# A new order of instructions, PSUM banks and probability buffers for a two-layer graph attention kernel

## What was changed

All five tables, `PLACE` and `TURN_PLACE` get other entries. Products, sizes and `IDLE_PRODUCTS` stay. Some small steps also change their engine (`w_hi 0 1` from ScalarE to VectorE, `w_lo 0 0` and `o_lo 2` from GpSimd to VectorE, and some `scale`, `clip`, `split_hi` and `value` evictions between ScalarE and VectorE or GpSimd). The VectorE step `fcol` gets the name `fcol_keep`, and a TensorE step in the bank of a `spread_a` waits for the later of two readers by position. The core of the diff, with the lines of TensorE's table at the start and the end of the kernel:

```diff
 TENSOR = {
-    "keep_clock 0": (0,),
-    "spread_a 2": (1,),
+    "keep_clock 1": (0,),
+    "spread_a 3": (1,),
     "spread_a 1": (2,),
...
     "turn_x m1": (5, None, None, None),
-    "keep_clock 1": (6,),
+    "keep_clock 0": (6,),
     "whole 0 1": (7,),
     "turn_x m0": (8, None, None, None),
     "whole 1 1": (9,),
-    "whole 0 0": (10,),
-    "fcol": (11, None, None, None),
-    "row h2": (12, 41, 53, 71),
-    "row h1": (13, 26, 46, 75),
-    "row h3": (14, 27, 55, 74),
-    "row h0": (15, 33, 48, 70),
-    "turn_x": (None, 16, 24, 52),
+    "fcol": (10, None, None, None),
+    "whole 0 0": (11,),
+    "row h3": (12, 27, 47, 80),
+    "row h2": (13, 42, 56, 72),
+    "row h1": (14, 29, 46, 71),
+    "turn_x": (None, 15, 24, 54),
+    "row h0": (16, 30, 50, 73),
     "whole 1 0": (17,),
...
-    "row last": (116, 118, 130, 134),
+    "row last": (114, 118, 129, 135),
...
-    "turn last": (123, 124, 135, None),
-    "attend last": (126, 128, 137, None),
-    "turn_x1 m0": (None, None, None, 129),
+    "turn last": (122, 124, 134, None),
+    "attend last": (125, 128, 136, None),
+    "turn_x1 m0": (None, None, None, 130),
     "turn_x1 m1": (None, None, None, 131),
-    "keep_clock 2": (136,),
+    "turn last m0": (None, None, None, 137),
     "turn last m1": (None, None, None, 138),
-    "turn last m0": (None, None, None, 139),
+    "attend last m0": (None, None, None, 139),
     "attend last m1": (None, None, None, 140),
-    "attend last m0": (None, None, None, 141),
+    "keep_clock 2": (141,),
 }
...
 SCALAR = {
...
-    "scores last": (162, 165, 175, 179),
+    "scores last": (153, 157, 166, 172),
...
-    "turn_hi last": (170, 171, 180, None),
+    "turn_hi last": (161, 163, 171, None),
...
 VECTOR = {
...
-    "last_result": (233, 238, 244, None),
+    "last_result": (252, 250, 255, None),
...
 PLACE = {
-    "keep_clock 0": (0,),
-    "spread_a 2": (0,),
-    "spread_a 1": (1,),
+    "keep_clock 1": (0,),
+    "spread_a 3": (0,),
+    "spread_a 1": (2,),
...
 TURN_PLACE = {
-    "h0": (1, 1, 1, 0),
-    "h1": (0, 0, 0, 1),
-    "h2": (0, 0, 1, 0),
-    "h3": (1, 1, 0, 0),
+    "h0": (0, 0, 0, 1),
+    "h1": (1, 0, 0, 0),
+    "h2": (1, 1, 1, 1),
+    "h3": (0, 1, 0, 1),
 }
...
-                return [(head_folded, folded_at[f"fold_heads {rest} {K - 1}", 0])] if what == "spread_a" else []
+                return [(head_folded, max(folded_at[f"fold_heads {rest} {k}", 0] for k in range(K)))] if what == "spread_a" else []
```

More of the change, by code:

```diff
@@ L60 @@
[L60 to L73, removed]
@@ L74 @@
-    "turn_x1": (105, 107, 122, None),
+    "fcol": (10, None, None, None),
[5 more added lines that the diff above has]
+    "row h0": (16, 30, 50, 73),
+    "whole 1 0": (17,),
+    "values 3": (None, 18, 40, 66),
+    "values 5": (None, 19, 35, 62),
+    "values 1": (None, 20, 49, 61),
+    "values 4": (None, 21, 37, 67),
+    "turn h2": (22, 53, 64, 86),
+    "values 2": (None, 23, 41, 63),
@@ new lines @@
+    "turn h3": (25, 39, 77, 90),
+    "attend h2": (26, 58, 74, 94),
+    "turn h1": (28, 38, 60, 91),
+    "attend h3": (31, 43, 82, 97),
+    "values 0": (None, 32, 44, 59),
+    "turn h0": (33, 48, 70, 79),
+    "attend h1": (34, 45, 69, 95),
+    "attend h0": (36, 57, 75, 83),
+    "merge 0": (51, 78, 87, 101),
+    "merge 1": (52, 76, 88, 102),
+    "row merge": (55, 84, 92, 104),
+    "turn merge": (65, 89, 98, None),
+    "attend merge": (68, 93, 100, None),
+    "ffn_up": (81, 96, 103, None),
@@ L75 @@
+    "ffn_down": (85, 99, 106, None),
+    "turn_x1": (105, 107, 123, None),
     "turn merge m0": (None, None, None, 108),
-    "last_values 0": (109, 115, 125, 132),
-    "last_values 1": (110, 114, 127, 133),
+    "last_values 1": (109, 115, 126, 133),
+    "last_values 0": (110, 116, 127, 132),
     "turn merge m1": (None, None, None, 111),
@@ L106 @@
[L106 to L146, removed]
@@ L159 @@
-    "elu_exps merge m1": (None, None, None, 159),
-    "scores last": (162, 165, 175, 179),
[L161 to L164, removed]
-    "turn_hi last": (170, 171, 180, None),
-    "x1_keep m0": (None, None, None, 174),
-    "turn_hi last m1": (None, None, None, 182),
+    "scores h3": (8, 29, 53, 104),
+    "x_hi": (None, 9, 22, 66),
+    "scores h1": (10, 28, 52, 93),
@@ new lines @@
+    "scores h2": (11, 48, 68, 91),
+    "exps h1": (12, 31, 63, 115),
+    "exps h2": (13, 58, 71, 99),
+    "scores h0": (14, 37, 56, 92),
+    "exps h3": (15, 32, 84, 108),
+    "whole_keep 1 0": (16,),
+    "value_hi 3": (None, 17, 44, 81),
+    "value_hi 4": (None, 18, 45, 85),
+    "turn_hi h2": (19, 65, 79, 116),
+    "value_hi 2": (None, 20, 46, 82),
+    "value_hi 5": (None, 21, 39, 77),
+    "turn_hi h3": (23, 41, 100, 127),
+    "exps h0": (24, 40, 78, 98),
+    "elu_exps h2": (25, 75, 96, 128),
@@ new lines @@
+    "turn_hi h1": (26, 42, 76, 122),
+    "value_hi 1": (None, 27, 54, 74),
+    "elu_exps h3": (30, 60, 110, 133),
+    "turn_hi h0": (33, 62, 90, 103),
+    "elu_exps h1": (34, 55, 94, 129),
+    "clip h1": (35, 59, 95, 130),
+    "value_hi 0": (None, 36, 57, 72),
+    "scale h3": (None, 38, None, 114),
+    "elu_exps h0": (43, 69, 97, 112),
+    "split_hi h3": (47, None, 113, None),
+    "scale h0": (None, 49, None, None),
+    "split_hi h2": (50, 87, None, 132),
+    "split_hi h0": (51, None, 107, 134),
@@ new lines @@
+    "merge_keep 0": (61, 106, 119, 139),
+    "merge_keep 1": (64, 101, 120, 140),
+    "scores merge": (67, 109, 123, 142),
+    "clip h0": (None, 70, None, 125),
+    "exps merge": (73, 117, 126, 143),
+    "turn_hi merge": (80, 121, 135, None),
+    "clip h2": (None, 83, None, None),
+    "split_hi h1": (None, 86, 102, None),
+    "elu_exps merge": (88, 124, 137, None),
+    "clip merge": (89, None, 138, None),
+    "ffn_relu": (105, 131, 141, None),
+    "clip h3": (None, None, 111, 136),
+    "scale merge": (None, 118, None, None),
@@ new lines @@
+    "x1_keep": (144, 149, 162, None),
+    "turn_hi merge m0": (None, None, None, 145),
+    "last_keep 1": (146, 154, 165, 170),
+    "last_keep 0": (147, 155, 164, 169),
+    "turn_hi merge m1": (None, None, None, 148),
+    "elu_exps merge m0": (None, None, None, 150),
+    "clip merge m0": (None, None, None, 151),
+    "elu_exps merge m1": (None, None, None, 152),
+    "scores last": (153, 157, 166, 172),
+    "ffn_relu m0": (None, None, None, 156),
+    "ffn_relu m1": (None, None, None, 158),
@@ L168 @@
+    "exps last": (159, 160, 168, 173),
+    "turn_hi last": (161, 163, 171, None),
+    "x1_keep m1": (None, None, None, 167),
+    "turn_hi last m1": (None, None, None, 174),
 }
@@ L189 @@
[L189 to L202, removed]
@@ L244 @@
[L244 to L254, removed]
-    "split_hi h3": (None, None, None, 180),
-    "var_eps x1": (181, 192, 209, None),
@@ L290 @@
-    "turn_hi last m0": (None, None, None, 245),
-    "last_result m1": (None, None, None, 246),
-    "last_result m0": (None, None, None, 247),
+    "norm_x m1": (5, None, None, None),
+    "var_eps x m0": (6, None, None, None),
+    "w_hi 0 1": (7,),
+    "fold_heads 0 1": (8,),
+    "fold_heads 1 1": (9,),
+    "norm_x m0": (10, None, None, None),
+    "fold_heads 1 0": (11,),
+    "fold_heads 3 0": (12,),
+    "fold_heads 2 1": (13,),
+    "fold_heads 2 0": (14,),
+    "fold_heads 3 1": (15,),
@@ new lines @@
+    "fold_heads 0 0": (16,),
+    "stats x": (None, 17, 19, 48),
+    "aggregate x": (None, 18, 24, 51),
+    "var_eps x": (None, 20, 27, 66),
+    "split_folds 0": (21,),
+    "fcol_keep": (22, None, None, None),
+    "make_mask 0": (23,),
+    "norm_x": (None, 25, 37, 90),
+    "w_lo 0 0": (26,),
+    "fold_out 6": (28,),
+    "mask_and_min h3": (29, 56, 109, 149),
+    "x_lo": (None, 30, 47, 101),
+    "mask_and_min h1": (31, 54, 88, 138),
+    "mask_and_min h2": (32, 87, 103, 128),
+    "fold_out 2": (33,),
@@ new lines @@
+    "fold_out 5": (34,),
+    "invert h2": (35, 91, 107, 140),
+    "invert h1": (36, 62, 97, 160),
+    "scale h2": (38, 93, 111, 153),
+    "mask_and_min h0": (39, 67, 96, 133),
+    "scale h1": (40, 64, 100, 161),
+    "invert h3": (41, 61, 131, 157),
+    "scale h3": (42, None, 134, None),
+    "value_lo 3": (None, 43, 83, 118),
+    "value_lo 2": (None, 44, 76, 120),
+    "value_lo 5": (None, 45, 69, 124),
+    "value_lo 4": (None, 46, 79, 129),
+    "invert h0": (49, 77, 115, 141),
+    "fold_out 1": (50,),
@@ new lines @@
+    "value_lo 1": (None, 52, 89, 113),
+    "scale h0": (53, None, 122, 142),
+    "fold_out 4": (55,),
+    "clip h2": (57, None, 143, 178),
+    "elus h2": (58, 121, 144, 182),
+    "fold_out 3": (59,),
+    "clip h3": (60, 92, None, None),
+    "elus h3": (63, 102, 156, 188),
+    "value_lo 0": (None, 65, 94, 108),
+    "elus h1": (68, 98, 135, 184),
+    "fold_out 0": (70,),
+    "turn_lo h3": (None, 71, 139, 177),
+    "split_hi h1": (72, None, None, 186),
+    "o_lo 2": (73,),
+    "clip h0": (74, None, 136, None),
@@ new lines @@
+    "turn_lo h1": (None, 75, 117, 170),
+    "o_hi 1": (78,),
```

(238 more changed lines are left out.)

120 lines of the change are left out of this document (7 added, 113 removed).

## The computation

```python
def gat_heads(x, adj, W, a):                    # per graph
    Wh = einsum('bnf,hfo->bhno', x, W)
    e = f1[:, :, :, None] + f2[:, :, None, :]   # f1, f2: Wh times the two halves of a
    e = where(adj > 0, leaky_relu(e), -1e9)
    return einsum('bhnm,bhmo->bhno', softmax(e), Wh)

h = relu(layernorm(x))
h = elu(gat_heads(h, adj, W_heads, a_heads))    # 4 heads of 256
out = elu(gat_heads(concat(h), adj, W_out, a_out))
y = relu(out @ w1 + b1) @ w2 + b2 + out
x = x + layernorm(y) * gamma + beta
h = relu(layernorm(x))
x = x + concat([softmax_attention(h @ W), h @ W])   # one head of 128, its own slope
```

## Baseline

| what | value |
| --- | --- |
| time, median of 3 runs | 141.52 us (140.79 to 141.75) |
| span of the profiled execution, slowest core | 140.0 us (the 8 cores: 137.8 to 140.0) |
| TensorE busy | 133.0 us, 95% of the span |
| VectorE busy | 117.4 us, 84% |
| ScalarE busy | 108.6 us, 78% |
| GpSimd busy | 28.4 us, 20% |
| chain of waits, share of TensorE | 87% |

### Profiler output for the unedited kernel

How to read it: one execution, slowest core, us unless ns; L and a number is a source line. 1 busy time by engine, 2 the same in 40 slices (tenths; PEclk the granted TensorE clock), 3 DMA queues, 4 the chain that set the end, 5 groups by cost and what they waited for, 6 DMA issues and landing times.

```text
span 140.0 us, 3015 instructions; the slowest of 8 cores (137.8 to 140.0 us)
## 1 busy us (share of the span) xinstructions
PE 133.0 (95%) x914; PEld 122.6 (88%) x914; DVE 117.4 (84%) x432; ACT 108.6 (78%) x296; POOL 28.4 (20%) x39
## 2 busy tenths in 40 slices
PE   7699899999999999999999999999999999999682
PEld 6178889989999999998999989999989989978481
DVE  0698399999999989899999599797989759998862
ACT  4044399999999999998989899968944387994760
POOL 2345604030197100002000000005033101135000
PEclk9999999999999999999999999999999999999998
DMA  4999876100000000000000000000000000000114
GB/s 113 208 300 311 201 93 81 51 2 0 2 0 5 0 0 0 5 0 2 5 2 0 0 0 5 0 0 0 0 5 0 2 2 0 5 0 0 75 75 150
DMA packets 5062, 5.95 MB, mean 43 GB/s; under 512 B 948, under 2 KB 3380, under 8 KB 5048
## 3 DMA queue, kind: packets, MB, share of 16 engines
q1 hardware_dynamic: 5040, 5.77, 17.1%
q10 hardware_dynamic: 8, 0.01, 0.0%
HBM read 4.73 MB, written 1.05 MB: 41 GB/s over the span
## 4 chain that ended last, share of the span: by engine, by line
PE 87%; DVE 5%; DMA 3%; issue 2%; ACT 1%; POOL 0%; POOLq 0%; DVEq 0%; ACTq 0%
PE ps L1466 41%; PE ps L1510 7%; PE ps L1580 7%; PE ps L1635 5%; PE ps L1538 5%; PE ps L1550 5%; PE ps L1656 4%; PE ps L1491 4%; DMA x_in<-in_x 3%; PE ps L1569 2%; PE ps L1679 2%; PE ps L1531 1%; PE ps L1650 1%; PE ps L1668 1%; DVE stats_x L1238 1%
## 5 line engine op out<-in xcount | busy, mean ns | idle before, releaser
L1466 PE MATMUL ps<-Wo_lo,cat_hi 128*128 128x258 f32 x64 | 18.5, 290 | 0.0
L1466 PE MATMUL ps<-Wo_hi,cat_hi 128*128 128x258 f32 x64 | 18.1, 283 | 0.0
L1466 PE MATMUL ps<-Wo_hi,cat_lo 128*128 128x258 f32 x64 | 18.1, 282 | 0.0
L968 ACT ACTIVATE work<-work,row_min_h 128x256 f32<-128x256 f32 x32 | 16.4, 538 | 0.4 <-DVE row_min_h L1262 0.4
L1002 ACT ACTIVATE work<-ps 128x512 f32<-128x512 f32 (+1 forms) x21 | 12.2, 581 | 4.2 <-PE ps L1538 3.0
L1303 DVE SCALAR_TENSOR_TENSOR work<-work,ps 128x512 f32<-128x512 f32 (+1 forms) x21 | 13.6, 653 | 0.9 <-ACT work L1008 0.8
L1466 PE MATMUL ps<-probsT_lo,val_hi 128*128 128x256 f32 x48 | 14.3, 298 | 0.0
L1262 DVE CUSTOM_DVE_ANT_0 work<-work,mask_first 128x256 f32<-128x256 f32 x36 | 13.6, 418 | 0.3 <-ACT work L961 0.3
L961 ACT ACTIVATE work<-ps,fcol_heads 128x256 f32<-128x256 f32 x32 | 13.4, 495 | 0.5 <-PE ps L1491 0.5
L1466 PE MATMUL ps<-probsT_hi,val_lo 128*128 128x256 f32 x48 | 13.4, 279 | 0.0
L1466 PE MATMUL ps<-probsT_hi,val_hi 128*128 128x256 f32 x48 | 13.4, 279 | 0.0
(11 more groups left out here) (152 smaller groups left out, 398.5 us busy)
## 6 DMA issues: line engine op xcount, KB each, us to landing
x_in<-in_x SPq DMA_DIRECT2D x4, 256.0 KB, 6.8
work<-in_L_gnn_W_heads SPq DMA_DIRECT2D x4, 256.0 KB, 5.4
work<-in_L_gnn_W_out SPq DMA_DIRECT2D x3, 256.0 KB, 7.5
out<-x_in SPq DMA_DIRECT2D x3, 256.0 KB, 2.0
adj_sb<-in_adj SPq DMA_DIRECT2D x1, 256.0 KB, 7.3
y_centred<-in_L_gnn_W_out SPq DMA_DIRECT2D x1, 256.0 KB, 9.3
late<-in_L_gnn_a_out SPq DMA_DIRECT2D x1, 256.0 KB, 9.4
Wu<-in_L_gnn_w SPq DMA_DIRECT2D x1, 256.0 KB, 8.1
```

Of the source, the lines that this page charges most:

```text
L968: nc.scalar.activation(probs_of(n, g)[:, m, :], probs_of(n, g)[:, m, :], ACT.Exp, scale=-1.0, bias=row_min[n][:, g, m:m + 1], accum_out=ro ...
L1466: ins = nc.tensor.matmul(out_ap, l, r, start=first and i == 0, stop=final and i == 2)
```

## On the chip

The kernel now needs 6.5% more time.

| what | before | after |
| --- | --- | --- |
| time, median | 141.52 us (140.79 to 141.75) | 150.55 us (150.22 to 151.75) |
| ratio to before, 95% interval | 1 | 1.065 (1.0605 to 1.0695) |
| profiled execution, time / span of its slowest core | span 140.0 us | 151.75 us / 149.9 us |

The account below looks back on a forecast made before the run. The prediction took TensorE, busy every microsecond from 20 to 120 us, to set the time. 141.5 + 0.6 (head) + 0.1 (end) gave 142.2 us, put at 142.0 as some head delay would likely be absorbed; range 140.2 to 143.5.

Parts of the forecast that it names:

- a new order can only open a gap there: TensorE, 20 to 120 us: busy every microsecond, so reordering can take nothing away there; no separate size given.
- The five idle products: Start, ahead of the first `whole`: their new place makes it begin 0.7 to 1.9 us later, 1.0 taken.
- the head loses 0.6: First 20 us: net loss of 0.6 us, from the idle products' delay against the gap that `fcol` covers.
- `fcol` ahead of the last `whole`: Start, `fcol` ahead of `whole 0 0`: covers the gap of about 0.35 us between it and the first `row`.
- The end loses 0.1 us: Last 17 us: scores cost about 0.4 us more, 0.3 us comes back, late stores add 0 to 1; net 0.1 lost.
- the late stores: End: the first graph's result and store move there, the store queue holds more at once, costing 0 to 1 us.
- The way to the other side: Faster TensorE pace earlier: head gains 1 us, tail gains the idle products' time, 140.0 us; faster by over 1%: 0.22.

## Looking back

### Why the prediction was wrong

It forecast 142.0 us, in a range up to 143.5, and the kernel takes 150.55. The main cause is VectorE: the change puts more of its work, and work stretched beside GpSimd, ahead of the first merge (the first graph's product with W_out), where VectorE had no time to spare, and TensorE then waits for it. Of 9.8 us of span (median core of the profiled executions) 7.8 are lost ahead of that merge (at 44.9 us before, at 52.7 after), and on a core that kept its full clock VectorE was busy for 29.82 of the 30 us ahead of it. With eight of the moved steps alone put on VectorE in the old order, everything else as before, the kernel took 146.94 us in place of 141.26: 5.7 us, with the first merge 6.0 us later and the rest as long as before. That shows the load to be enough for more than half of the loss. It does not show that it is all that the new order pays: with the steps taken off VectorE again the changed kernel took 153.25 us, since its order then makes the merge late through ScalarE and through GpSimd, which does the last of W_out from 49 to 55 us. What in the new order does this beyond the load stays open. Of the 1.8 us behind the first merge 1.2 are one wait for a split of VectorE's, and 0.6 come behind the last merge product.

Point by point:

- *TensorE is busy throughout from 20 to 120 us, so a new order can only open a gap there, and what can be won or lost lies in the first 20 us and the last 17.* This is the step that failed. The first half is right, and it did open gaps, 5.9 us of those 100 on one core; but they got no term of their own, as if a queue with no gap were safe. The same stretch of the old trace shows why it was not: from 20.6 to 46.7 us VectorE was busy for 25.78 us of 26.10 and ScalarE for 25.85. The diff moves eight steps of that stretch or ahead of it from ScalarE and GpSimd to VectorE, about 6.5 us when they were moved alone, and they were paid nearly in full (5.7 us); none was priced.
- *The five idle products delay the first `whole` by 0.7 to 1.9 us, 1.0 of it taken; with 0.35 us won back the head loses 0.6.* They did take 2.34 us in their new place, and with the bank of the first `whole` (the first graph's products with the heads' weights) changed alone it began 1.4 us later than before (medians), as the sum has it. In the changed kernel that bank held it longer, 3.2 us in all. The products behind it then ran faster than before on six cores of eight (the first eight in 2.0 to 2.3 us, in place of 3.1 to 3.75), so that TensorE was ready for the second graph's values at 20.4 us in place of 19.1: 1.25 us lost ahead of them, twice the forecast. With that bank changed alone it was ready at 19.4 and the kernel took 150.46 us, so by itself this delay is not what the time pays for.
- *`fcol` ahead of the last `whole` covers a gap of 0.35 us.* No wait is left there after; too small to be seen in the time.
- *The end loses 0.1 us, and the late stores up to 1.* From the last merge product to the end of the span the median core took 29.8 us before and 30.5 after. The 0.6 us lie inside what was allowed; which of these parts cost them was not told apart.
- *The way to the other side was a faster head.* The faster pace did come, on six cores, and won nothing, since the first `whole` began later and VectorE was later still. The other side of the range was the one that mattered, and there the middle had no price.

TensorE's clock was mostly a consequence. On five of the eight cores TensorE waited 2.3 to 3.7 us for VectorE's hT_lo (the low part of the second graph's turned input), and over the 8 us from 24 to 32 us its granted clock was 0.66 to 0.88, a mix of the levels 1.2 and 2.4 GHz; the other three had waited 0.7, 0.8 and 2.3 us and kept 1.00. On the slowest core, at 0.66, products of 344 columns began every 0.29 us in place of 0.16, and from the first values to the first merge it took 31.0 us; the other four with a lower clock took 29.7 to 29.9, and the three at 1.00 took 28.5 to 29.4. So the clock added up to 2.5 us on a core of this execution. But with VectorE's and GpSimd's first steps on the last part of W_out moved back, hT_lo was waited for no more than 1.1 us, the clock was 1.00 on all cores, and the kernel still took 149.83 us. The Trainium skill, page "TensorE: Matmul & The Clock Gate", Part 1, says that the half clock is the resting state and that activity releases it; this trace agrees in that the lower clock came behind TensorE's waits.

### What to carry to other kernels

Where one engine is busy without a gap, look at the others in the same window before calling the stretch safe. Here three engines were nearly full, and 6.5 us of steps moved from two of them to the third cost 5.7 us. The first place to compare is a step ahead of which both orders have done the same work. The largest wait in a list need not be the one that sets the time: with two early steps on W_out moved back, a wait of 3.3 us on one core fell to 1.0 and the kernel gained 0.7 us. On four cores the first merge then came at 49.7 to 50.2 us, but on the other four TensorE had itself been slower at the start, and the merge came at 51.5 to 52.6; the slowest core sets the time, so look at all of them. And before moving GpSimd's work in time, see what VectorE does there.

### What the runs showed of the hardware

A VectorE step of 0.41 to 0.42 us with two inputs in SBUF (a mask with its minimum, a fold) took 1.21 to 1.47 us where it began beside a GpSimd TENSOR_TENSOR of 1.22 to 1.44 us, and ended about 0.3 us behind it. In the kernel before, folds that take one operand from PSUM ran beside GpSimd's `w_lo` steps, TENSOR_TENSOR too, in 0.41 us. With three more GpSimd steps moved into the masks' stretch six VectorE steps in a row took 3.9 us more and the kernel lost 1.7 us. The Trainium skill, page "SBUF — State Buffer", section "Who interferes with whom", has it that a VectorE instruction with two SBUF inputs contends with a GpSimd instruction that reads SBUF, and that one with a single SBUF input outside the two-port modes does not. The traces agree: the masks and folds above with the first, the folds of the kernel before with the second. A clip, with one input in SBUF, took 1.52 us beside such a GpSimd step in place of 0.41; no row shows which mode it ran in.
